# Decoder layer on one core: the weight split cut into six column blocks and moved, and the attention scores written as two 64-column matmuls instead of one of 128

## The chip, the cores and the metric

One NeuronCore of a Trainium2 chip runs the whole layer in one launch. The metric is the device time of that launch in microseconds (us); it is compared as the median of several runs. Besides, one execution was recorded by the hardware profiler, and all rows below come from that record. The engines are named PE (matmul; PEld is its weight load), DVE (vector), ACT (scalar), POOL (gpsimd) and SP (which issues the DMAs).

## The reference, cut to what matters

The layer is three residual blocks, each followed by a layer norm, on x of 32 sequences x 64 tokens x 512 channels: self-attention, cross-attention, and a feed-forward layer with signed weights. The change touches the self-attention alone:

```python
q = (x @ Wq).reshape(B, T, 32, 128)      # 32 query heads of size 128
k = (x @ Wk).reshape(B, T, 8, 128)       # 8 key/value groups
v = (x @ Wv).reshape(B, T, 8, 128)
q, k = rope(q), rope(k)
scores = einsum('bgrtd,bgsd->bgrts', q, k) * 128 ** -0.5   # 4 heads r to each group g
probs = softmax(where(causal, scores, -inf))
out = einsum('bgrts,bgsd->bgrtd', probs, v)
x = layernorm(x + out @ Wo + bo)
```

T is 64, so the scores of one sequence and one head are a 64 x 64 matrix over 128 channels.

## The kernel before, in words

The self-attention runs over 8 groups, and in each group over 4 chunks of 512 tokens (8 sequences): 32 passes, numbered n = 4 g + c. Every engine has its own instruction list, written by hand; the order in it is the order of the code, and engines meet at semaphores only. The function `iteration` exists once for each engine and writes one pass of it; `over_groups` writes group 0 out, loops over groups 1 to 6 in hardware, and writes group 7 out. Each pass also finishes the attention of the pass before, m = n - 1.

A pass on PE, in order: `project` for the keys (block j = 0) and the four query heads (j = 1 to 4), with `attention_a` (two times four transposes of the probabilities of pass m, line 342) after j = 3; the value projection (j = 5); `attention_b` (probabilities times values); four transposes of the values; four `out_project` of pass m; and last `score` (line 378). A projection is twelve matmuls: float32 operands are split into a high and a low part, so that high x high, low x high and high x low are summed (lines 331 to 333). The scores are not split: they are plain float32 matmuls, and the trace has two records for each. `score` writes, for each of 8 sequences and 2 pairs of heads, one matmul with 128 stationary columns (two heads x 64 tokens) and 64 moving columns: 16 matmuls, 32 records a pass. They go into two PSUM banks, and each bank has its own signal, `scored`.

DVE, in a pass: `shift(m)` (two mask additions out of PSUM, line 890; two row maxima, line 896; two subtractions, line 900), `times_cos` for j = 0 and 1 (line 880), `sums(m)` (line 908), `normalise_probs(m)` (line 918, which `attention_a` waits for), `times_cos` for j = 2 to 4 with `turn_low` after j = 3, the low parts of the mixed values (`mixed_low`), the low part of the values (`v_low`), and between them the additions of the output projections to the residual (`add`, line 944). ACT moves each projection's halves crosswise (`swap`, line 640), runs the exponentials (line 661) after the first swap, and makes the high parts. POOL multiplies by the sine and adds (`rotate`, lines 1198 and 1206).

The weights of a group come by DMA into one staging buffer, `stage`, first wqkv (128 x 4 x 768) and then wo, in turn. In the last chunk of a group (c = 3) DVE copies the next group's wqkv into `w_high` in one instruction (`split_w_high`, line 839, 128 x 3072), after the third `mixed_low` and once all projections of the pass are done; POOL then subtracts it from `stage` in one instruction (`split_w_low`, line 1186) after its rotations. PE waits for that ahead of the next group's first projection, and SP waits for it (`load_wo`) before it fills `stage` with wo. In the first chunk (c = 0) DVE copies wo at the end of the pass (`split_wo_high`, line 845), and POOL makes `wo_low` from it (line 1191). Only the first group's wqkv is split column block by block, at the start.

Of the kernel before, what the change touches and what calls it, by code (L numbers as in the profile page):

```python
# [29 lines left out]
ALU = mybir.AluOpType  # L30
ACT = mybir.ActivationFunctionType
AX_X = mybir.AxisListType.X
F32 = mybir.dt.float32
# [34 lines left out]
def decoder_layer(nc, x, ctx, wqkv, wo, attn_bo, consts, x_wq, x_bq, x_wk, x_bk, x_wv, x_bv,  # L68
                  x_wo, x_bo, f_w, f_bias, f_gate, f_in, f_out, out):
    outer = ExitStack()  # L70
    with outer:
# [168 lines left out]
        def _(sp):  # L240
# [9 lines left out]
                    sp.dma_start(bo_row, attn_bo.partition_broadcast(P)).then_inc(bo_loaded, 16)  # L250

            def load_wo(g):
                sp.wait_ge(w_low_done, g + PROJ_TILES)
                sp.dma_start(stage_wo, wo[g]).then_inc(wo_loaded, 16)

            def load_wqkv(g):
# [53 lines left out]
        def _(pe):  # L310
# [59 lines left out]
            def score(n, first):  # L370
                pe.wait_ge(rotated, ROPE_TILES * (n + 1))
                if not first:
                    pe.wait_ge(masked, 2 * n)
                for h in range(2):
                    for b in range(4 * h, 4 * h + 4):
                        for j in range(2):
                            col = (score_columns(b, j) % 8) * T
                            last = mm(ps[:, BANK_SCORE + h, col:col + T],  # L378
                                      q_rot[:, j, b, :, :].rearrange("p a t -> p (a t)"),
                                      k_rot[:, b * T:(b + 1) * T], start=True, stop=True)  # L380
                    last.then_inc(scored, 1)

            def attention_a(m):
# [9 lines left out]

            def iteration(n, g, c, first, last_group):
                m = n - 1
                if c == 0 and not first:
                    pe.wait_ge(w_low_done, g + PROJ_TILES)
                for j in range(ROPE_TILES):
                    if j == 0 and not first:
                        pe.wait_ge(v_low_done, n)  # L400
                    if j == 1 and not first:
                        pe.wait_ge(v_copied, n)
                    if j >= 2:
                        pe.wait_ge(cos_done, ROPE_TILES * n + j - 1)
                    if first and j < CHUNKS:
                        turn_x(j)
                    if first and j == 0:
                        pe.wait_ge(x_low_done, PAIRS)
                    if first:
                        pe.wait_ge(w_low_done, j + 1)  # L410
                    project(j, c)
                    if j == REP - 1 and not first:
                        attention_a(m)
                pe.wait_ge(cos_done, ROPE_TILES * n + REP)
                if first:
                    pe.wait_ge(w_low_done, PROJ_TILES)
                project(REP + 1, c)
                if not first:
                    attention_b(m)
                pe.wait_ge(cos_done, ROPE_TILES * n + ROPE_TILES)  # L420
                pe.wait_ge(v_copied, n + 1)
                for r in range(PAIRS):
                    last = nc.tensor.transpose(ps[:, BANK_PROJ, r * P:(r + 1) * P],
                                               v_turn[:, r * P:(r + 1) * P], ident)
                last.then_inc(v_turned, 1)
                if first:
                    pe.wait_ge(x_low_done, TILES)
                if last_group and c == CHUNKS - 1:
                    score(n, first)
                if not first:  # L430
                    if c == 0:
                        pe.wait_ge(wo_low_done, g)
                    if c == 1:
                        pe.wait_ge(wo_low_done, g + 1)
                    for r in range(PAIRS):
                        out_project(m, r)
                if not (last_group and c == CHUNKS - 1):
                    score(n, first)
# [388 lines left out]
        def _(dve):  # L827
# [4 lines left out]

                return v.tensor_tensor(dst, src, high, ALU.subtract)  # L833

            def split_w_high(g, n):
                dve.wait_ge(wqkv_loaded, 16 * g + 16)
                if n is not None:
                    dve.wait_ge(projected, PROJ_TILES * n)
                v.tensor_copy(w_high[:, :, :], stage[:, :, :]).then_inc(w_high_done, 1)

            def split_wo_high(g, n):
                dve.wait_ge(wo_loaded, 16 * g + 16)
# [223 lines left out]
            def iteration(n, g, c, first, last_group):  # L1066
# [2 lines left out]
                last_chunk = last_group and c == CHUNKS - 1  # L1069
                if not first:  # L1070
                    shift(m)
                times_cos(n, c, 0)
                if first:
                    split_x_low(1)
                times_cos(n, c, 1)
                if not first:
                    sums(m)
                    normalise_probs(m)
                for j in range(2, ROPE_TILES):
                    if first and j < CHUNKS:  # L1080
                        split_x_low(j)
                    times_cos(n, c, j)
                    if first and j == REP - 1:
                        add_bias(0)
                    if j == REP - 1 and not first:
                        turn_low(m)
# [6 lines left out]
                for b in range(2):  # L1093
                    rows = slice(b * T, (b + 1) * T)
                    last = low(v_low[rows, :, b, :], ps[rows, BANK_PROJ, :].rearrange("p (r d) -> p r d", r=PAIRS),
                               v_high[rows, :, b, :].bitcast(F32))
                last.then_inc(v_low_done, 1)
                if last_chunk:
                    dve.wait_ge(projected, ALL * PROJ_TILES)
                    first_stats(0)  # L1100
                    shift(n)
                if not first:
                    if first_group:
                        dve.wait_ge(biased, n * PAIRS)
                    add(m, mc, 0)
                    mixed_low(m, 2)
                    if c == CHUNKS - 1 and not last_group:
                        split_w_high(g + 1, n + 1)
                    add(m, mc, 1)
                    mixed_low(m, 3)  # L1110
                    if last_chunk:
                        sums(n)
                        normalise_probs(n)
                        dve.wait_ge(bias_loaded, BIASES)
                    add(m, mc, 2)
                    if last_chunk:
                        dve.wait_ge(small_loaded, SMALL)
                        sign_tile(0)
                    add(m, mc, 3)
# [61 lines left out]
        def _(pool):  # L1181
            gp = nc.gpsimd

            def split_w_low(g):
                pool.wait_ge(w_high_done, g + PROJ_TILES)
                gp.tensor_tensor(w_low[:, :, :], stage[:, :, :], w_high[:, :, :].bitcast(F32),
                                 ALU.subtract).then_inc(w_low_done, 1)

            def split_wo_low(g):
# [17 lines left out]
                                 ALU.add).then_inc(rotated, 1)  # L1207

            for j in range(PROJ_TILES):
                cols = slice(j * D, (j + 1) * D)  # L1210
                pool.wait_ge(w_high_done, j + 1)
                gp.tensor_tensor(w_low[:, :, cols], stage[:, :, cols], w_high[:, :, cols].bitcast(F32),
                                 ALU.subtract).then_inc(w_low_done, 1)

            def iteration(n, g, c, first, last_group):
                rotate(n, c, 0, first)
                for j in range(1, ROPE_TILES):
                    rotate(n, c, j, first)
                if c == CHUNKS - 1 and not last_group:
                    split_w_low(g + 1)  # L1220
                if c == 0:
                    split_wo_low(g)

# [129 lines left out]
```

## Time and profile before

| | us |
|---|---|
| median of 3 runs | 1344.92 (1344.59 to 1347.85) |
| the profiled execution, its own time | 1345.22 |
| its span, first to last instruction | 1343.4 |
| PE busy, share of the span | 94% |
| mean granted PE clock, share of full speed | 0.981 |

The span is what the trace covers; the 1.8 us between it and the execution's own time are around the first and last instruction. The 32 passes of the self-attention take the span up to about 1140 us, the cross-attention and the feed-forward layer the rest. A record of a matmul overlaps the next one's, so the time of a stretch on PE is read from start to start.

### The profile page before, as it was taken

The numbers are of one execution on the slowest core, as the hardware profiler recorded it, in microseconds if no ns is written. First come the engines' busy times: TensorE is split into PE (matmuls) and PEld (weight loads), VectorE is DVE, ScalarE is ACT, GpSimd is POOL, SyncE is SP. The second block draws the span as 40 slices with busy tenths as digits, with TensorE's granted clock in tenths as the row PEclk, the third lists the DMA queues.
The fourth block names the chain that finished last, engine by engine and source line by source line (L and its number), as shares of the span: only waits on it lengthen the run. The fifth ranks groups of instructions, "written<-read, shape, count | busy, mean of one in ns | idle before, by whom it ended". The sixth has DMA issues, their size and how long they took to land.

```text
span 1343.4 us, 23726 instructions
## 1 busy us (share of the span) xinstructions
PE 1268.9 (94%) x8928; PEld 1059.4 (79%) x8928; DVE 876.3 (65%) x1378; ACT 569.8 (42%) x994; POOL 642.2 (48%) x575
## 2 busy tenths in 40 slices
PE   7899999999999999999999999999999999788875
PEld 6788888888888888888888888888888887576664
DVE  6666765566566666666556656665566567889983
ACT  4434443344433444444444343443344445345552
POOL 5633543354335443545335533543354334357774
PEclk9899999999999999999999999999999999989996
DMA  6100110001000010001000100010000002001110
GB/s 216 50 1 1 36 48 0 1 32 37 10 0 24 7 47 0 0 31 47 0 0 31 47 0 0 31 47 0 0 32 0 1 1 60 32 27 59 57 37 36
DMA packets 12831, 36.47 MB, mean 27 GB/s; under 512 B 2737, under 2 KB 3377, under 8 KB 10849
## 3 DMA queue, kind: packets, MB, share of 16 engines
q1 hardware_dynamic: 12768, 35.61, 7.7%
q8 instruction: 43, 0.70, 0.2%
q14 instruction: 20, 0.16, 0.0%
HBM read 31.41 MB, written 4.19 MB: 27 GB/s over the span
## 4 chain that ended last, share of the span: by engine, by line
PE 69%; DVE 16%; issue 7%; POOL 5%; ACT 2%; DMA 0%; DVEq 0%; SPq 0%; POOLq 0%; ACTq 0%
PE ps L331 9%; PE ps L365 9%; PE ps L366 8%; PE ps L367 8%; PE ps L333 8%; PE ps L332 8%; PE ps L378 8%; DVE prob L918 4%; PE ps L355 2%; PE ps L356 2%; DVE row_sum L908 2%; ACT swapped L640 2%; DVE by_cos L880 2%; PE ps L342 2%; DVE stats L949 1%
## 5 line engine op out<-in xcount | busy, mean ns | idle before, releaser
L1198 POOL TENSOR_TENSOR swapped<-swapped,const 128x512 f32<-128x512 f32 x160 | 218.4, 1365 | 382.4 <-ACT swapped L640 379.9
L640 ACT ACTIVATE swapped<-ps 64x512 f32<-64x512 f32 x320 | 189.9, 594 | 493.1 <-PE ps L333 491.2
L331 PE MATMUL ps<-x_high,w_high 128*128 128x512 f32 x768 | 307.6, 401 | 1.5 <-DVE x_low L833 1.4
L333 PE MATMUL ps<-x_high,w_low 128*128 128x512 f32 x768 | 300.5, 391 | 0.0
L332 PE MATMUL ps<-x_low,w_high 128*128 128x512 f32 x768 | 300.5, 391 | 0.0
L365 PE MATMUL ps<-wo_high,o_high 128*128 128x512 f32 x512 | 206.3, 403 | 0.7 <-DVE o_low L833 0.7
L366 PE MATMUL ps<-wo_low,o_high 128*128 128x512 f32 x512 | 199.9, 390 | 0.0
L367 PE MATMUL ps<-wo_high,o_low 128*128 128x512 f32 x512 | 199.7, 390 | 0.0
L1206 POOL TENSOR_TENSOR q_rot<-by_cos,swapped 128x512 f32<-128x512 f32 x128 | 166.4, 1300 | 48.4 <-DVE by_cos L880 40.8
L880 DVE TENSOR_TENSOR by_cos<-ps,const 128x512 f32<-128x512 f32 x160 | 107.5, 686 | 105.0 <-ACT swapped L640 92.2
L331 PEld LDWEIGHTS ps<-x_high,w_high 128*128 128x128 f32 x768 | 144.9, 189 | 36.3 <-DVE by_cos L880 6.0
L333 PEld LDWEIGHTS ps<-x_high,w_low 128*128 128x128 f32 x768 | 144.7, 188 | 31.8
L332 PEld LDWEIGHTS ps<-x_low,w_high 128*128 128x128 f32 x768 | 144.9, 189 | 28.3
L944 DVE TENSOR_TENSOR resid<-ps,resid 128x512 f32<-128x512 f32 x128 | 88.5, 691 | 106.7 <-PE ps L367 105.7
L378 PEld LDWEIGHTS ps<-k_rot,q_rot 128*128 128x128 f32 x1024 | 121.6, 195 | 3.4 <-issue 1.0
L833 DVE TENSOR_TENSOR o_low<-ps,o_high 128x512 fp32r<-128x512 f32 x128 | 85.1, 686 | 59.1 <-ACT o_high L640 59.1
L378 PE MATMUL ps<-k_rot,q_rot 128*128 128x64 f32 x1024 | 120.3, 277 | 0.8 <-POOL q_rot L1206 0.8
L365 PEld LDWEIGHTS ps<-wo_high,o_high 128*128 128x128 f32 x512 | 96.1, 188 | 29.3 <-DVE o_low L833 10.9
L367 PEld LDWEIGHTS ps<-wo_high,o_low 128*128 128x128 f32 x512 | 96.2, 188 | 20.7
L366 PEld LDWEIGHTS ps<-wo_low,o_high 128*128 128x128 f32 x512 | 96.3, 188 | 17.8
L640 ACT ACTIVATE o_high<-ps 128x512 fp32r<-128x512 f32 x128 | 73.1, 597 | 75.1 <-PE ps L367 74.7
L833 DVE TENSOR_TENSOR pt<-ps,pt 64x512 fp32r<-64x512 f32 x128 | 88.2, 689 | 19.2 <-ACT pt L640 17.3
(107 smaller groups left out, 1769.3 us busy)
## 6 DMA issues: line engine op xcount, KB each, us to landing
stage<-in_wqkv SPq DMA_DIRECT2D x7, 1536.0 KB, 6.6
stage<-in_wo SPq DMA_DIRECT2D x8, 1024.0 KB, 4.8
resid<-in_x SPq DMA_DIRECT2D x4, 1024.0 KB, 12.3
ctx_t<-in_ctx SPq DMA_DIRECT2D x16, 256.0 KB, 2.8
out<-final SPq DMA_DIRECT2D x16, 256.0 KB, 2.0
stage<-in_wqkv SPq DMA_DIRECT2D x1, 1280.0 KB, 8.5
raw_w<-in_f_w SPq DMA_DIRECT2D x1, 1024.0 KB
stage<-in_wqkv SPq DMA_DIRECT2D x1, 256.0 KB, 3.8
```

Of the source, the lines that this page charges most:

```text
L331: mm(acc, w_high[:, k, cols], x_high[:, k, tok], start=(k == 0), stop=False)
L332: mm(acc, w_high[:, k, cols], x_low[:, k, tok], start=False, stop=False)
L333: last = mm(acc, w_low[:, k, cols], x_high[:, k, tok], start=False, stop=(k == KT - 1))
L365: mm(acc, o_high[:, r % 2, h, :], wo_high[:, h, :], start=(h == 0), stop=False)
L366: mm(acc, o_high[:, r % 2, h, :], wo_low[:, h, :], start=False, stop=False)
L367: last = mm(acc, o_low[:, r % 2, h, :], wo_high[:, h, :], start=False, stop=(h == REP - 1))
L378: last = mm(ps[:, BANK_SCORE + h, col:col + T], q_rot[:, j, b, :, :].rearrange("p a t -> p (a t)"), k_rot[:, b * T:(b + 1) * T], start=Tru ...
L640: return nc.scalar.activation(dst, src, ACT.Copy)
L833: return v.tensor_tensor(dst, src, high, ALU.subtract)
L880: v.tensor_tensor(by_cos[:, slot, :].rearrange("p (b t) -> p b t", t=T), ps[:, bank, :].rearrange("p (b t) -> p b t", t=T), cos.unsqueeze( ...
L1198: gp.tensor_tensor(part, part, sin.unsqueeze(1).to_broadcast([P, 8, T]), ALU.mult)\
L1206: gp.tensor_tensor(dst, by_cos[:, slot, :].rearrange("p (b t) -> p b t", t=T), part, ALU.add).then_inc(rotated, 1)
```

## The change

Three functions change, and the waits that go with them. `score` writes two matmuls where it wrote one: each takes one head (64 stationary columns) and writes it to its own half of the PSUM partitions; the place of `score` in the pass stays. `split_w_high` and `split_w_low` take a block number j and treat 128 columns of each of the four row blocks (128 x 512). DVE's six blocks stand in the pass c = 3 right behind `times_cos` of the same j (j = 0 to 4) and behind `v_low` (j = 5); POOL's six stand where its one stood. `w_low_done` counts six to a group, so that PE waits ahead of each projection of a pass c = 0 for its own block, and SP for the sixth.

```diff
             def load_wo(g):
-                sp.wait_ge(w_low_done, g + PROJ_TILES)
+                sp.wait_ge(w_low_done, PROJ_TILES * (g + 1))
...
                             col = (score_columns(b, j) % 8) * T
-                            last = mm(ps[:, BANK_SCORE + h, col:col + T],
-                                      q_rot[:, j, b, :, :].rearrange("p a t -> p (a t)"),
-                                      k_rot[:, b * T:(b + 1) * T], start=True, stop=True)
+                            for half in range(2):
+                                last = mm(ps[half * T:(half + 1) * T, BANK_SCORE + h, col:col + T],
+                                          q_rot[:, j, b, half, :], k_rot[:, b * T:(b + 1) * T],
+                                          start=True, stop=True)
...
-                if c == 0 and not first:
-                    pe.wait_ge(w_low_done, g + PROJ_TILES)
...
-                    if first:
-                        pe.wait_ge(w_low_done, j + 1)
+                    if c == 0:
+                        pe.wait_ge(w_low_done, PROJ_TILES * g + j + 1)
                     project(j, c)
...
-                if first:
-                    pe.wait_ge(w_low_done, PROJ_TILES)
+                if c == 0:
+                    pe.wait_ge(w_low_done, PROJ_TILES * (g + 1))
                 project(REP + 1, c)
...
-            def split_w_high(g, n):
+            def split_w_high(g, n, j):
+                cols = slice(j * D, (j + 1) * D)
                 dve.wait_ge(wqkv_loaded, 16 * g + 16)
-                if n is not None:
-                    dve.wait_ge(projected, PROJ_TILES * n)
-                v.tensor_copy(w_high[:, :, :], stage[:, :, :]).then_inc(w_high_done, 1)
+                dve.wait_ge(projected, PROJ_TILES * n + j + 1)
+                v.tensor_copy(w_high[:, :, cols], stage[:, :, cols]).then_inc(w_high_done, 1)
...
+                last_of_group = c == CHUNKS - 1 and not last_group
                 times_cos(n, c, 0)
...
+                if last_of_group:
+                    split_w_high(g + 1, n, 0)
                 times_cos(n, c, 1)
+                if last_of_group:
+                    split_w_high(g + 1, n, 1)
                 if not first:
                     sums(m)
                     normalise_probs(m)
...
                     times_cos(n, c, j)
+                    if last_of_group:
+                        split_w_high(g + 1, n, j)
...
                 last.then_inc(v_low_done, 1)
+                if last_of_group:
+                    split_w_high(g + 1, n, REP + 1)
...
                     mixed_low(m, 2)
-                    if c == CHUNKS - 1 and not last_group:
-                        split_w_high(g + 1, n + 1)
                     add(m, mc, 1)
...
-            def split_w_low(g):
-                pool.wait_ge(w_high_done, g + PROJ_TILES)
-                gp.tensor_tensor(w_low[:, :, :], stage[:, :, :], w_high[:, :, :].bitcast(F32),
+            def split_w_low(g, j):
+                cols = slice(j * D, (j + 1) * D)
+                pool.wait_ge(w_high_done, PROJ_TILES * g + j + 1)
+                gp.tensor_tensor(w_low[:, :, cols], stage[:, :, cols], w_high[:, :, cols].bitcast(F32),
                                  ALU.subtract).then_inc(w_low_done, 1)
...
                 if c == CHUNKS - 1 and not last_group:
-                    split_w_low(g + 1)
+                    for j in range(PROJ_TILES):
+                        split_w_low(g + 1, j)
```

## Rows read from the trace of the kernel before

**Rows 1.** The page's head and part 1: engine, busy us (share), instructions.

```profile
span 1343.4 us, 23726 instructions
PE 1268.9 (94%) x8928; PEld 1059.4 (79%) x8928; DVE 876.3 (65%) x1378; ACT 569.8 (42%) x994; POOL 642.2 (48%) x575
```

**Rows 2.** The page's part 4: the chain that ended last, share by engine.

```profile
PE 69%; DVE 16%; issue 7%; POOL 5%; ACT 2%; DMA 0%; DVEq 0%; SPq 0%; POOLq 0%; ACTq 0%
```

**Rows 3.** Timeline of PE (start us, us, line, xcount): one pass's scores and what follows.

```profile
359.61 3.68 PE L378 MATMUL ps<-k_rot,q_rot 128*128 128x64 f32 x32
363.10 0.48 PE L331 MATMUL ps<-x_high,w_high 128*128 128x512 f32 x1
```

**Rows 4.** Weight loads by line: duration in ns, least/median/most, first and last start.

```profile
L378 PEld LDWEIGHTS ps<-k_rot,q_rot x1024: 186/192/333, 38.7 to 1126.2; 128*128 128x128 f32 x171
...
L496 PEld LDWEIGHTS ps<-xk_turn,xq_turn x512: 129/135/228, 1156.8 to 1295.1; 64*64 64x64 f32 x171
```

**Rows 5.** Timeline of PE in the cross-attention: matmuls on 64 x 64 tiles.

```profile
1201.20 0.68 PE L485 MATMUL ps<-blocks,resid 64*64 64x64 f32 x32
1201.81 0.50 PE L592 MATMUL ps<-sign_w,u_high 128*128 128x512 f32 x1
...
1206.58 0.69 PE L496 MATMUL ps<-xk_turn,xq_turn 64*64 64x64 f32 x32
1207.09 0.65 PE L525 MATMUL ps<-xv,y 64*64 64x64 f32 x32
1207.56 0.61 PE L455 MATMUL ps<-ctx_t,blocks 64*64 64x256 f32 x8
```

**Rows 6.** Timeline of DVE, from a pass c = 0 into c = 1.

```profile
325.22 1.22 DVE L845 CAST wo_high<-stage 128x2048 fp32r<-128x2048 f32 x1
...
328.13 0.69 DVE L890 TENSOR_TENSOR prob<-ps,const 128x512 f32<-128x512 f32 x1 [1.09 <-PE ps L378]
...
329.92 2.32 DVE L900 TENSOR_TENSOR prob<-prob,row_max 128x512 f32<-128x512 f32 x2
...
334.90 0.69 DVE L880 TENSOR_TENSOR by_cos<-ps,const 128x512 f32<-128x512 f32 x1 [1.86 <-ACT swapped L640]
```

**Rows 7.** Timeline of POOL, the same stretch.

```profile
326.51 4.58 POOL L1191 TENSOR_TENSOR wo_low<-stage,wo_high 128x2048 fp32r<-128x2048 f32 x1 [14.01 <-DVE wo_high L845]
```

**Rows 8.** Timeline of ACT, the same stretch: first and second swap.

```profile
331.03 1.20 ACT L640 ACTIVATE swapped<-ps 64x512 f32<-64x512 f32 x2 [11.35 <-PE ps L333]
...
333.67 1.20 ACT L640 ACTIVATE swapped<-ps 64x512 f32<-64x512 f32 x2 [0.26 <-PE ps L333]
```

**Rows 9.** Timeline of PE, the same pass: the second four transposes.

```profile
339.97 0.66 PE L342 MATMUL ps<-const,prob 128*128 128x128 f32 x4 [0.46 <-DVE prob L918]
```

**Rows 10.** Timeline of DVE in a pass c = 3.

```profile
264.98 1.27 DVE L908 TENSOR_REDUCE row_sum<-prob 128x8 f32<-128x512 f32 x2
...
266.40 2.99 DVE L918 TENSOR_TENSOR prob<-prob,row_inv 128x512 f32<-128x512 f32 x2
...
283.35 1.75 DVE L839 CAST w_high<-stage 128x3072 fp32r<-128x3072 f32 x1
```

**Rows 11.** Timeline of POOL in the same pass c = 3.

```profile
264.48 1.29 POOL L1198 TENSOR_TENSOR swapped<-swapped,const 128x512 f32<-128x512 f32 x1
...
267.21 1.62 POOL L1198 TENSOR_TENSOR swapped<-swapped,const 128x512 f32<-128x512 f32 x1
```

**Rows 12.** The first group's block copies, by line: ns, least/median/most.

```profile
L865 DVE CAST w_high<-stage x6: 416/965/1515, 5.1 to 16.3; 128x512 fp32r<-128x512 f32 x6
```

**Rows 13.** Timeline of PE: the first pass's scores.

```profile
38.74 6.30 PE L378 MATMUL ps<-k_rot,q_rot 128*128 128x64 f32 x32 [0.84 <-POOL q_rot L1206]
```

**Rows 14.** Timeline of PE in the last pass: its third output projection.

```profile
1132.75 0.50 PE L365 MATMUL ps<-wo_high,o_high 128*128 128x512 f32 x1 [0.72 <-DVE o_low L833]
```

**Rows 15.** Windows (busy us and count by engine, PE clock, DMA, GB/s) around the first scores.

```profile
36.00:39.50 3.50, 1.42 (x11) 1.21 (x12) 1.19 (x2) 1.54 (x3) 1.26 (x1) 1.00 0.00 0
39.50:49.80 10.30, 10.30 (x39) 9.24 (x39) 7.03 (x9) 0.82 (x2) 4.55 (x1) 0.50 0.13 31
```

More of the change, by code:

```diff
@@ L1209, in _ @@
             for j in range(PROJ_TILES):
[L1210 to L1213, printed above, removed]
+                split_w_low(0, j)
             def iteration(n, g, c, first, last_group):
```

## The prediction

> **What bounds the kernel now.** I read the head of the page first: PE is busy for 94% of the span, no other engine for more than 65% [rows 1]. The chain of waits agrees, with 69% on PE, but leaves 16% to DVE [rows 2]; so I went to the timelines, to see where in a pass PE waits for DVE. In a pass it does so once: the second four transposes start after 0.46 us of idling for the normalised probabilities [rows 9]. So PE's own work sets the time of a pass, except at this point, where a chain through DVE ends last: second projection, its swap on ACT, `times_cos` 1, sums, normalisation, transposes. Whatever makes the chain up to the normalisation longer is paid in full; whatever makes PE's work outside it shorter is won in full.
>
> **The scores.** One pass's scores take from 359.61 to 363.10, 3.49 us for 32 records, 109 ns each [rows 3], for only 64 moving columns. I read this as the time of loading 128 stationary columns, since a load's record is 192 ns for 128 columns and 135 ns for 64 [rows 4]: half the columns, some 57 ns less. After the change there are 64 records a pass, each with half the load, on two tiles side by side. The trace has no 128 x 64 tile; the nearest on one side are the 64 x 64 tiles of the cross-attention, four of them in turn: 32 records in 0.47 us (1207.09 to 1207.56), 14.7 ns a record [rows 5]. With four tiles at work that is 58.8 ns for a record on its own tile, which fits the 57 ns. Two of those four tiles share their rows and differ in their columns, as the two new ones do. So I take 64 x 58.8 / 2 = 1.88 us. The change of tile costs 0.04 us on the way in (the first block of 64 x 64 takes 0.51 instead of 0.47) and 0.14 on the way out (0.61 from line 485 to the 128-column line 592) [rows 5]. Sum 2.06 us; a pass wins 3.49 - 2.06 = 1.43 us. Bounds: 64 x 14.7 ns = 0.94 us below, and above 64 records at the full 109 ns, 6.98 us. I stay with 1.88, as both readings of a 64-column load give it.
>
> Not all 32 passes win that. The first pass's scores run mostly at half clock, 6.30 us against 3.68 [rows 13]; there I take 1.43 x 6.30 / 3.68 = 2.4 us. In the last pass the scores stand ahead of the output projections, and PE already idles 0.72 us there for a chain of DVE's that starts ahead of the scores [rows 14]; what the scores give is waited away, so nothing. Gain: 30 x 1.43 + 2.4 = 45.3 us.
>
> **Where cover goes: the passes c = 1.** At the end of a pass c = 0 DVE copies wo, and POOL subtracts it from 326.51 to 331.09 [rows 7]. DVE's two subtractions of the row maximum (both operands in SBUF) become ready at 329.92, yet the two take 2.32 us and end at 332.24 [rows 6]: they stand until POOL is done at 331.09 and then need 0.58 us each. Now this is free, because ACT only ends the first swap at 332.23, and the second swap starts at 333.67 [rows 8], as in other passes. With shorter scores the projections start 1.43 us earlier, but POOL's subtraction does not: it hangs on the copy of wo, which comes ahead of the scores' end (325.22 [rows 6]). The mask of the second bank (now 328.13) and the maxima come earlier, at 328.7, and wait for 331.09 all the same. And the first swap now ends at 330.80, so POOL has its sine multiplication ready the moment its subtraction ends. The two engines then take turns, as in the normalisation of a pass c = 3 (below): first half to 331.67, POOL 1.29 us to 332.96, second half to 333.53, its exponential on ACT about 0.6 us, and the second swap, queued behind it on ACT, at 334.2. Without the hold it would start at 333.67 - 1.43 = 332.24. So the chain to the transposes is 1.96 us late, and PE with it. Seven passes (groups 1 to 7; in group 0 the clock is low and the projection too late to meet POOL): 13.7 us. Bounds: 0.7 us a pass if POOL does not get between the halves (the second exponential then ends at 332.95), 2.6 if one more POOL instruction does.
>
> **The weight split.** Seven copies of 1.75 us leave the end of the passes c = 3 [rows 10]; 42 blocks of 128 x 512 come, which at the start of the kernel took 416 to 1515 ns, median 965 [rows 12]: short when POOL is idle, long when it is not. Nothing but DVE's own order hides them.
> - Block 0 stands where DVE idles 1.86 us before `times_cos` 1 in another pass [rows 6]. Nothing.
> - Block 1 stands between `times_cos` 1 and the sums, in the chain. At 264.98, where the sums start now [rows 10], POOL is in a sine multiplication until 265.77 [rows 11]; then the copy, 0.42, to 266.2. Sums and reciprocals take 1.42 (264.98 to 266.40 [rows 10]): 267.6. POOL's next addition has meanwhile ended at about 267.5 and its next multiplication runs to 268.8; the two halves follow, to 269.95. Now they end at 266.40 + 2.99 = 269.39. Late by 0.6 us; bounds 0.1 (the copy meets no POOL) and 1.5 (the longest block). The present 2.99 us for two halves and POOL's 1.62 instead of 1.29 [rows 10, 11] show the turns that I counted with above.
> - Blocks 2 to 4 delay `times_cos` 3 and 4 and `turn_low`, for which PE has two projections of work left before it needs them. I take nothing; one block late would be 0.97 us a pass.
> - Block 5 stands behind `v_low`, ahead of the first addition and the third `mixed_low`. These end at 283.35 now, where the old copy starts [rows 10]; PE's third output projection waits for that `mixed_low`, and I take it to have no slack. POOL is then in the blocks of `w_low`, so the median 0.97 us; bounds 0.3 and 1.5.
>
> The copy that leaves gives nothing back: behind it DVE has only additions that PE does not wait for at once. Bound: 1.75 us a pass. POOL's six blocks cost what one did, begin at the end of its rotations instead of after the copy, and are done before the pass ends; the waits of PE ahead of each projection of c = 0 and SP's for the sixth block are met by then. Were they not, PE would stand with everything behind it. SP's load of wo only moves forward. Loss: 7 x (0.6 + 0.97) = 11.0 us.
>
> **Sum.** 45.3 - 13.7 - 11.0 = 20.6 us. From the profiled execution's 1345.2: 1324.6; the median of the runs is 0.3 lower: 1324.3.
>
> **The rivals.**
> - *The two engines do not meet.* POOL does not get between the halves, and the copies slip past POOL: 7 x 0.7 and 7 x 0.4 us lost instead. 45.3 - 7.7 = 37.6 us won: 1307. For it: the turns depend on 0.3 us of order. Against: the present trace shows them in every normalisation.
> - *Slower: the two column halves do not run side by side.* Then 64 x 58.8 ns = 3.76 us, with the change of tile 3.94: 0.45 us more than now, in 31 passes 14 us, and the blocks' 11.0 on top: 1370. At the full 109 ns a record it is 1464. From scores of about 3.1 us on (0.37 us won in 30 passes, 11 us) the blocks' price decides and the kernel is slower. For it: twice the instructions, and no such tile in the trace. Against: four tiles of 64 x 64 do overlap, two and two on the same rows [rows 5]. The Trainium skill (TensorE: Matmul & The Clock Gate, Part 3: Packing small matmuls — row/col tiling) has a rule that would bring this about: a weight load overlaps running matmuls only where the row group differs, and two column halves have the same rows. By that rule the time would be that of this rival; the 14.7 ns of rows 5 speak against it, as two row groups alone would not reach four at once.
> - *The longer stalls lower the clock.* In the passes c = 1 PE would idle some 2.4 us around the transposes. At the start of the kernel 1.42 us of work in 3.5 preceded a stretch at clock 0.50, so 1.2 GHz [rows 15], and the scores there cost 2.6 us more [rows 13]. Seven such stretches: 18 us, 1342. Against: dense work on both sides of the stall.
>
> **Chances.** Forecast 0.52, no meeting 0.25, clock 0.08, slower 0.08, and 0.07 for something between the last two and no change. A difference of under 0.3%, 4 us, can't be told from none. Faster 0.86, same 0.05, slower 0.09. The forecast's own range is 1312 to 1334 (0.7 to 2.6 us a pass in c = 1, 0.4 to 2.5 in c = 3); with the first rival inside and the clock's edge, 1304 to 1340.
>
> **What would show it.** Scores: 64 records in about 1.9 us, the next projection 2.06 us after their start; 3.9 or more would prove the second rival. Passes c = 2 and c = 0: 1.43 us shorter. Passes c = 1: no shorter than now, with the subtractions of line 900 longer than 3 us for two, and PE idle over 2 us at line 342. Passes c = 3: idle about 1 us at line 342, and an idle before the third output projection. A granted clock below 1 in the middle of the span would speak for the third rival.

## The result, and the profile after

The changed kernel takes 1369.46 us (median of 4 runs, 1367.59 to 1370.18) where the kernel before took 1345.15 (4 runs beside it): a ratio of 1.0165, with a 95% interval of 1.0149 to 1.0182. It became slower by 24 us, and 1324.3 had been forecast, 20.6 us faster. The profiled execution of it took 1369.39 us by its own time, with a span of 1367.6. Chips differ a little from one series of runs to the next (the kernel before had medians of 1345.15, 1349.6, 1347.11 and 1347.09 us), so the experiments below are compared by their ratio to the kernel before on the same chip.

From the page of the changed kernel: its head, part 1, its instruction queue and its chain by engine (columns as in [rows 1] and [rows 2]):

```profile
span 1367.6 us, 25938 instructions
PE 1244.8 (91%) x9952; PEld 1015.7 (74%) x9952; DVE 910.5 (67%) x1413; ACT 570.4 (42%) x994; POOL 648.4 (47%) x610
q8 instruction: 91, 1.49, 0.5%
PE 62%; DVE 19%; issue 10%; POOL 4%; ACT 4%; DMA 0%; DVEq 0%; SPq 0%; POOLq 0%; ACTq 0%
```

Against [rows 1, 2]: PE is busy 24.1 us less (1268.9 to 1244.8), and the span is 24.2 us longer. So PE's work shrank as it should, and PE idles 48 us more. In the chain "issue" rose from 7% to 10% and DVE from 16% to 19%. The mean granted clock fell from 0.981 to 0.966. PE has 1024 more matmuls and as many more weight loads: 32 of each in a pass. One line of the page before has no part in the forecast, that of the queue which brings instructions (packets, MB, share of 16 engines): it moved 91 packets now, and 43 in the kernel before:

```profile
q8 instruction: 43, 0.70, 0.2%
```

The view of waits names what PE idles for (columns: line, what it waited for, us in total, times, longest; line numbers of the changed kernel, where `score` is line 379):

```profile
PE ps L331 <- issue: 16.3, 5, 3.5
PE ps L331 <- DVE by_cos L881: 15.1, 8, 2.7
...
PE ps L342 <- DVE prob L919: 12.2, 28, 0.8
PE ps L365 <- DVE o_low L832: 11.2, 8, 2.1
...
PE ps L332 <- issue: 7.2, 5, 1.6
```

The second and the fourth line belong to the passes c = 1 and c = 3, where losses were forecast. The first and the last were not: ten stalls, 23.5 us, that wait for nothing the profile shows, in five places, two to a place.

To see where in the kernel these lie I took the start of each pass's scores from the timelines and the time from one to the next. A row "c = 0" is a time that ends with the scores of a pass c = 0.

| us between the starts of the scores | before | after |
|---|---|---|
| c = 0, groups 2 to 6 | 35.16 to 35.19 | 40.87, 41.02, 41.31, 41.12, 41.77 |
| c = 0, group 1; group 7 | 34.69; 35.02 | 34.10; 33.60 |
| c = 1, groups 2 to 6 | 35.16 to 35.20 | 35.58 to 35.63 |
| c = 1, group 1; group 7 | 35.19; 35.05 | 36.55; 36.50 |
| c = 2, groups 1 to 6 | 35.19 to 35.20 | 33.79 to 33.81 |
| c = 3, groups 2 to 6 | 35.33 to 35.37 | 35.66 to 35.74 |

The five bad passes are those of the hardware loop that come after a jump back: the loop runs over groups 1 to 6, so it jumps five times, into groups 2 to 6. Group 1 is entered from above and group 7 is written out; neither is longer than before. Group 7 wins 1.42 us there, as the passes c = 2 do, and group 1 0.59. The timeline of PE in the changed kernel around the first jump (start us, duration, engine, line, operands, [idle before <- releaser]):

```profile
287.55 2.09 PE L379 MATMUL ps<-k_rot,q_rot 128*64 128x64 f32 x64
293.09 0.79 PE L331 MATMUL ps<-x_high,w_high 128*128 128x512 f32 x1 [3.46 <-issue]
...
296.32 0.58 PE L332 MATMUL ps<-x_low,w_high 128*128 128x512 f32 x1 [1.16 <-issue]
```

The scores end at 289.63; the first projection of the next group starts 3.46 us later, runs four matmuls, and stops again for 1.16 us. The weights were not what it waited for. The six blocks of POOL's `w_low`, on the same kernel's timeline, begin at 275.11 and are done at 282.91, ten microseconds before:

```profile
275.11 7.80 POOL L1195 TENSOR_TENSOR w_low<-stage,w_high 128x512 fp32r<-128x512 f32 x6
```

And the clock falls behind the stall. The changed kernel's windows (the last three columns are the granted clock, the DMA share and GB/s):

```profile
284.00:287.00 3.00, 3.00 (x14) 2.47 (x14) 0.69 (x1) 0.00 (x0) 0.00 (x0) 1.00 0.94 336
...
292.00:295.00 3.00, 1.91 (x4) 1.49 (x5) 0.76 (x2) 0.00 (x0) 0.00 (x0) 0.55 0.03 5
295.00:300.00 5.00, 3.84 (x12) 2.91 (x11) 0.00 (x0) 0.26 (x1) 0.00 (x0) 0.58 0.00 0
300.00:328.00 28.00, 27.54 (x134) 22.66 (x133) 16.38 (x24) 14.41 (x25) 13.15 (x10) 1.00 0.01 1
```

After 3.46 us of idling the projections run close to the lower of the two levels (0.55 and 0.58 of 2.4 GHz) until about 300, and their records are 0.63 us long instead of 0.39. This pass is 7.1 us longer than the 33.8 us that a pass c = 0 takes without the stall (e3 below): 4.6 us are the two stalls, and 2.5 are left for the clock.

### The profile page after: what moved, and what is told of

Read it like the earlier page. It is cut to its first block, busy times and chain, and to the rows that moved or that the text cites. A ratio compares the mean times of both kernels' runs of the same rounds, so it can differ in the third digit from the quotient of the medians.

```text
span 1367.6 us, 25938 instructions
## 1 busy us (share of the span) xinstructions
PE 1244.8 (91%) x9952; PEld 1015.7 (74%) x9952; DVE 910.5 (67%) x1413; ACT 570.4 (42%) x994; POOL 648.4 (47%) x610
## 4 chain that ended last, share of the span: by engine, by line
PE 62%; DVE 19%; issue 10%; POOL 4%; ACT 4%; DMA 0%; DVEq 0%; SPq 0%; POOLq 0%; ACTq 0%
PE ps L331 9%; PE ps L332 8%; PE ps L333 8%; PE ps L365 8%; PE ps L366 7%; PE ps L367 7%; PE ps L379 4%; DVE prob L919 4%; PE ps L355 2%; PE ps L356 2%; DVE row_sum L909 2%; ACT swapped L639 2%; PE ps L342 2%; DVE stats L950 1%; DVE w_high L840 1%
## 5 line engine op out<-in xcount | busy, mean ns | idle before, releaser
L331 PE MATMUL ps<-x_high,w_high 128*128 128x512 f32 x768 | 314.8, 410 | 33.0 <-issue 16.3
L332 PE MATMUL ps<-x_low,w_high 128*128 128x512 f32 x768 | 307.1, 400 | 7.2 <-issue 7.2
L333 PE MATMUL ps<-x_high,w_low 128*128 128x512 f32 x768 | 306.8, 399 | 0.0
L331 PEld LDWEIGHTS ps<-x_high,w_high 128*128 128x128 f32 x768 | 148.4, 193 | 74.7 <-DVE by_cos L881 22.5
L333 PEld LDWEIGHTS ps<-x_high,w_low 128*128 128x128 f32 x768 | 148.6, 194 | 40.8 <-issue 8.5
L332 PEld LDWEIGHTS ps<-x_low,w_high 128*128 128x128 f32 x768 | 148.7, 194 | 29.6
L832 DVE TENSOR_TENSOR v_low<-ps,v_high 64x512 fp32r<-64x512 f32 x64 | 44.1, 689 | 77.9 <-ACT v_high L639 77.4
L639 ACT ACTIVATE v_high<-ps 64x512 fp32r<-64x512 f32 x128 | 75.9, 593 | 28.0 <-PE ps L422 26.9
```

What stands on the lines that cost most here:

```text
L331: mm(acc, w_high[:, k, cols], x_high[:, k, tok], start=(k == 0), stop=False)
L332: mm(acc, w_high[:, k, cols], x_low[:, k, tok], start=False, stop=False)
L333: last = mm(acc, w_low[:, k, cols], x_high[:, k, tok], start=False, stop=(k == KT - 1))
L639: return nc.scalar.activation(dst, src, ACT.Copy)
```

## The experiments

Two theories stood at first. **F:** PE's instruction list in the loop has become longer than what stays ready across the jump back, so it is fetched anew at each jump. **W:** PE stands at its waits for the blocks of `w_low`, which the trace records as nothing.

### e1: the scores alone; e2: the weight split alone

e1 is the kernel before with the new `score`, e2 the changed kernel with the old one:

```diff
-                            last = mm(ps[:, BANK_SCORE + h, col:col + T],
-                                      q_rot[:, j, b, :, :].rearrange("p a t -> p (a t)"),
-                                      k_rot[:, b * T:(b + 1) * T], start=True, stop=True)
+                            for half in range(2):
+                                last = mm(ps[half * T:(half + 1) * T, BANK_SCORE + h, col:col + T],
+                                          q_rot[:, j, b, half, :], k_rot[:, b * T:(b + 1) * T],
+                                          start=True, stop=True)
```

> The kernel before with the 64-column scores alone; the weight split stays one copy at the end of the pass c = 3. Theory F (fetch): the longer PE loop body is fetched anew at each jump back of the hardware loop, so the first pass of groups 2 to 6 is some 41 us long here too; 1345 - 45 (scores) + 14 (passes c = 1) + 5 (PE waits about 0.7 us for the whole w_low, 7 times) + 37 (5 jumps at 7.4 us) = 1356 us. Theory W (waits): the long first pass comes from the weights split in blocks, which this kernel does not have; 1319 us.

> The changed kernel with the 128-column scores of before, so the split in blocks alone. Theory F: no long first pass, since the PE loop body has its old length; 1345 + 11 (blocks 1 and 5 in the passes c = 3) = 1356 us, range 1348 to 1360. Theory W: the first pass of groups 2 to 6 stays 6 to 7 us longer; 1385 to 1395 us.

Measured: e1 1365.41 us, ratio 1.0137 (1.0098 to 1.0176); e2 1359.25, ratio 1.0078 (1.0061 to 1.0094). In e1 the first passes of groups 2 to 6 take 41.51, 42.49, 41.38, 42.20 and 43.03 us and the instruction queue moves 91 packets; in e2 they take 35.24 and the queue moves 43. So the stall comes with the 64 additional PE instructions of the scores, and the waits for the blocks have no part in it: W falls. e1 came out 9 us above the 1356 expected: the kernel before is 4.5 us slower on this chip, and the five first passes average 42.1 us, where some 41 were expected. The two kernels also part the other two costs: e1 has the longer passes c = 1 (35.6 us in groups 1 to 6) but c = 3 of only 33.9 to 34.0, and e2 has c = 1 of 35.2 as before but c = 3 of 37.07. The split by itself costs 10.5 us (0.0078 of 1349.6), and the passes c = 3 account for it: 37.07 instead of 35.35 us, seven times 1.7, so 12 us in the profiled executions.

### e3 and e4: PE's list written out

e3 is the changed kernel and e4 the kernel before, each with this edit; the other engines keep their loop:

```diff
-            with eng.Fori(1, G - 1) as g:
-                for c in range(CHUNKS):
-                    iteration(g * CHUNKS + c, g, c, False, False)
+            if eng is nc.tensor:
+                for g in range(1, G - 1):
+                    for c in range(CHUNKS):
+                        iteration(g * CHUNKS + c, g, c, False, False)
+            else:
+                with eng.Fori(1, G - 1) as g:
+                    for c in range(CHUNKS):
+                        iteration(g * CHUNKS + c, g, c, False, False)
```

> The changed kernel with PE's instruction list written out for all groups instead of looping over groups 1 to 6; the other engines loop as before. Theory F: there is no jump back, so no long first pass: 1369 - 37 = 1332 us, and some 4 us less if written-out passes save 0.17 us each as they do in group 7; 1326 to 1334. Theory W: nothing moves, 1365 to 1370.

> The kernel before with PE's list written out in the same way: the control for the last one. Theory F: its loop showed no stall, so it wins only the 0.17 us that a written-out pass is shorter, 24 times: 1341 us, 1338 to 1345. Theory W: the same.

Measured: e3 1337.27 us, ratio 0.9917 (0.9900 to 0.9933); e4 1348.55, ratio 0.9995 (0.9986 to 1.0005). With no jump on PE the stalls are gone, all first passes of groups 2 to 6 take 33.79, and the change is faster than the kernel before by 0.8%. The same edit does nothing for the kernel before, whose loop did not stall; the gain expected there was wrong: the passes of groups 1 to 6 take the same 35.2 looped and written out, and those of group 7 are as short as before (35.0). e3 came out 3 us above its expected range, which had counted 4 us for the same gain, on a chip where the kernel before took 1349.6. In its trace the passes c = 1 of groups 2 to 6 take 36.6 us, 1.0 more each than in the changed kernel; a low clock goes with them (below). The waits of PE in e3 (columns as above; its lines are five further down) have no "issue" among the larger ones:

```profile
PE ps L336 <- DVE by_cos L886: 15.3, 8, 2.9
...
PE ps L370 <- DVE o_low L837: 12.4, 8, 2.1
PE ps L347 <- DVE prob L924: 12.2, 23, 0.8
```

### e5, e9 and e10: the kernel before with a longer loop

These are the kernel before with nothing but waits added to PE's looped passes, on a signal that has been there since the start. Counted in instructions they are 64 a pass in e5, 32 in e9 and 8 in e10. The edit of e10 writes 16 waits a pass, four behind each of four output projections, and by the count below two of them make one instruction; e9 writes 16 and e5 32 where it has 4.

```diff
                     for r in range(PAIRS):
                         out_project(m, r)
+                        if not isinstance(n, int):
+                            for _ in range(4):
+                                pe.wait_ge(const_loaded, 16)
```

> The kernel before, with 64 waits more a pass on PE in the looped groups alone, all on a signal that came at the start of the kernel: as many instructions more in the loop body as the 64-column scores bring (256), with no work and no change of tile. Theory F (fetch, by the length of PE's loop body): the first pass of groups 2 to 6 is 5 to 7 us longer, PE idles ahead of its first projection without a releaser, and the instruction queue moves about 90 packets instead of 43; 1370 to 1385 us against 1345 to 1350. Rival T (the stall comes from the jump back right behind matmuls on half tiles): nothing but the waits' own issue, under 3 us in all.

> The kernel before with 32 waits more a pass on PE in the looped groups, half of those of the padded kernel before this one (128 more in the loop body instead of 256). Theory F, if what decides is whether the whole body still lies ready: either the full long first pass of some 41 to 42 us in groups 2 to 6 (1375 us), or none at all (1345 to 1350). Rival (the stall grows with the body's length): half of it, first passes of about 38 us, 1360.

> The same with 8 waits more a pass (32 more in the loop body). Theory F: as the last one, all or nothing; if that one stalls and this one does not, the limit lies between 32 and 128 instructions above the body of before. Rival (growth with length): first passes of about 36 us, 1350 to 1353.

Measured: e5 1379.38 us, ratio 1.0243 (1.0226 to 1.0261); e9 1380.42, ratio 1.0247 (1.0216 to 1.0277); e10 1377.65, ratio 1.0226 (1.0196 to 1.0256). The page of e10 (head, and the instruction queue) and its timeline of PE at the first jump:

```profile
span 1376.8 us, 23918 instructions
...
q8 instruction: 88, 1.44, 0.4%
```

```profile
289.23 3.68 PE L378 MATMUL ps<-k_rot,q_rot 128*128 128x64 f32 x32
294.98 0.79 PE L331 MATMUL ps<-x_high,w_high 128*128 128x512 f32 x1 [2.07 <-issue]
...
298.74 0.59 PE L332 MATMUL ps<-x_low,w_high 128*128 128x512 f32 x1 [1.70 <-issue]
```

The head counts 192 executed instructions more than [rows 1], 32 in each of six turns of the loop. That is enough: two stalls at the same two lines as in the changed kernel, first passes of groups 2 to 6 of 41.41, 42.89, 41.94, 41.53 and 41.44 us, and the other passes as they were. Four and eight times as many (e9: 43.07, 42.09, 41.56, 41.53, 42.73; e5: 41.43, 42.86, 41.92, 41.63, 41.39) cost hardly more. So the price does not grow with the length: it is all or nothing, paid once the loop is too long. Of matmuls and loads the body holds 1440 records in the kernel before (360 a pass) and 1696 in the changed one; with its waits I count about 1,530 and 1,790 instructions, and about 1,560 in e10. The limit lies between 1,530 and 1,560 for this loop; the runs around it all start the loop at the same place in the list, so the length and the place are not told apart. The scores of e5, e9 and e10 are the old ones, so the half tiles ahead of the jump are not the cause.

The queue says what is done at a jump. From the first jump to near the end of the loop, the kernel before, and then the changed kernel and e10 (in a window of the trace of each; 284 to 1005, 284 to 1030 and 284 to 1005 us):

```profile
q8 instruction: 1, 0.02, 0.0%
```

```profile
q8 instruction: 46, 0.75, 0.4%
```

```profile
q8 instruction: 44, 0.72, 0.4%
```

One packet in 721 us against 46 and 44: before, the loop ran for five turns from what was already there, now some nine packets come with every turn. At the changed kernel's first jump one packet starts in each of the two stalls (windows 289.6 to 293.1 and 293.1 to 296.4 us):

```profile
q8 instruction: 1, 0.02, 2.5%
```

```profile
q8 instruction: 1, 0.02, 2.5%
```

The rest of the nine come spread over the turn, without a stall. That the packets carry PE's list can be read from e4, where that list alone is longer, by five bodies, and no jump is left on PE. Its page has 28 packets more than the 43 of the kernel before:

```profile
q8 instruction: 71, 1.16, 0.4%
```

The Trainium skill (Runtime: NRT & Kernel Launch, Instruction fetch mechanics) states that a taken branch to a target outside the current two-page window (a page is a block of instructions) has to fetch the target's page before execution goes on, and that sequential code is fetched ahead. The traces agree with both where the body is long: the jumps stall (3.46 and 1.16 us), and the written-out list of e3, six times as long, does not. The same section gives 2048 instructions for PE's store; by my count bodies of 1,560 and 1,790 already stall, so here the measurement decides.

### e6, e7 and e8: the other two costs, and a version that beats both

All three start from e3. e6 cuts POOL's `wo_low` into four instructions. e7 moves block 1 behind the normalisation and block 5 behind the third `mixed_low`. e8 takes the four instructions of e6, puts DVE's copy of the weights back to one instruction at its old place, and keeps POOL's six blocks:

```diff
-                gp.tensor_tensor(wo_low[:, :, :], stage_wo, wo_high[:, :, :].bitcast(F32),
-                                 ALU.subtract).then_inc(wo_low_done, 1)
+                for h in range(REP):
+                    last = gp.tensor_tensor(wo_low[:, h, :], stage_wo[:, h, :], wo_high[:, h, :].bitcast(F32),
+                                            ALU.subtract)
+                last.then_inc(wo_low_done, 1)
```

```diff
                 times_cos(n, c, 1)
-                if last_of_group:
-                    split_w_high(g + 1, n, 1)
                 if not first:
                     sums(m)
                     normalise_probs(m)
+                if last_of_group:
+                    split_w_high(g + 1, n, 1)
...
                 last.then_inc(v_low_done, 1)
-                if last_of_group:
-                    split_w_high(g + 1, n, REP + 1)
...
                     mixed_low(m, 2)
+                    if last_of_group:
+                        split_w_high(g + 1, n, REP + 1)
```

> The changed kernel, PE's list written out, and POOL's wo_low in four instructions of 128x512 instead of one of 128x2048. Theory L (turns of the two engines): DVE's subtractions of the row maximum wait for a quarter at most, so the two end before the second swap is due, and the passes c = 1 fall from 36.6 to 33.8 to 34.2 us, with no lower clock in them: 1337 - 7 x 2.6 = 1319. Rival: the passes c = 1 are long for another reason (the copy of wo on DVE): 1335 to 1339.

> The changed kernel, PE's list written out, with DVE's block 1 moved behind the normalisation and block 5 behind the third mixed_low. Theory: these two blocks are what the passes c = 3 pay; they fall from 35.7 to about 34.0 us: 1337 - 7 x 1.7 = 1325. Rival: the six blocks' sum on DVE is what is paid, wherever they stand: 1335 to 1339.

> A version meant to be faster: 64-column scores, PE's list written out, DVE's copy of the weights whole and where it was before the change, POOL's w_low in six blocks with PE's waits for each, and POOL's wo_low in four pieces. All passes 33.6 to 34.1 us: 1337 - 7 x 2.6 - 7 x 1.8 = 1306 us, 1302 to 1312. If the passes c = 1 or c = 3 keep their length, 1319 to 1325.

Measured: e6 1315.92 us, ratio 0.9769 (0.9752 to 0.9785); e7 1321.59, ratio 0.9811 (0.9782 to 0.9840); e8 1304.17, ratio 0.9693 (0.9676 to 0.9711). e6 takes the passes c = 1 of groups 1 to 6 from 36.55 to 36.60 us in e3 to 33.88 to 33.94. e7 takes the passes c = 3 from some 35.7 to 34.1. e8 has both, and is 3.1% faster than the kernel before. So each of the two costs that the forecast had named can be taken away by itself, without touching the scores.

## Why the prediction was wrong

Passes by kind, the change in us between the starts of the scores summed over all of them; the forecast's column follows from its own steps:

| part of the span | forecast | measured |
|---|---|---|
| ahead of the first scores | 0 | +1.4 |
| c = 0, groups 2 to 6 (5 passes) | -7.2 | +30.2 |
| c = 0, groups 1 and 7 | -2.9 | -2.0 |
| c = 1 (8) | +1.3 | +3.8 |
| c = 2 (8) | -11.4 | -10.9 |
| c = 3 (7), without the last pass | +1.0 | +1.6 |
| last pass's start; from its scores to the end | -1.4; 0 | -1.4; +1.6 |
| sum, before rounding | -20.6 | +24.2 |

**The step that failed.** It is the one on the scores: "After the change there are 64 records a pass". It priced the additional records by their time on the array and put all else that they bring at nothing, without a reason; that there are twice as many instructions came up in one rival, as an argument that they might not overlap. What 64 more PE instructions in each of four looped passes do to the loop itself was given no cost and no bound. Of the 44.8 us between forecast and result, 37 lie in the five passes behind a jump: 37.1 us by their sum against the same passes of e3 (206.1 - 5 x 33.8). e3, e1 and e10 show the cause from three sides: without the jump it is gone, with the scores alone it is there, and with 32 idle instructions in the old loop it is there too. The forecast's one statement on passes c = 0, "1.43 us shorter", held only where no jump comes ahead (33.8 us in e3).

**Its range.** The bounds that stand beside the range, 0.7 to 2.6 and 0.4 to 2.5 us a pass, add up to 1307 to 1335 us, not to 1312 to 1334. Neither has a term for the jump.

**The scores themselves: right.** On the timeline of PE in the changed kernel 64 records take 2.02 us from the start of the scores to the next projection, where [rows 3] had 3.49 and 2.06 was forecast:

```profile
364.01 2.09 PE L379 MATMUL ps<-k_rot,q_rot 128*64 128x64 f32 x64
366.03 0.50 PE L331 MATMUL ps<-x_high,w_high 128*128 128x512 f32 x1
```

The passes c = 2 fell by 1.39 us (forecast 1.43) and the first scores from 6.06 to 3.37 us, start to start: 2.7 won, forecast 2.4. The rival "slower" gave 1370, almost the measured time, by a mechanism that did not occur, so its number was luck: the column halves do run side by side. The records start in pairs, 6 to 7 ns apart, and one pair follows the other every 58 ns; that is 31.6 ns a record over the whole block, where one after the other they were to take 58.8 ns each. The rule of the Trainium skill that it leaned on (TensorE: Matmul & The Clock Gate, Part 3: Packing small matmuls — row/col tiling), that a load overlaps only where the row group differs, does not agree with these rows.

**Passes c = 1: the size was near, the place was not.** The loss against a pass c = 2 is 1.80 us (35.59 - 33.79), forecast 1.96. DVE, POOL and ACT of the changed kernel do as worked out, each on its own timeline (the subtractions, `wo_low`, the second swap):

```profile
332.66 4.63 DVE L901 TENSOR_TENSOR prob<-prob,row_max 128x512 f32<-128x512 f32 x2
337.21 0.68 DVE L881 TENSOR_TENSOR by_cos<-ps,const 128x512 f32<-128x512 f32 x1
```

```profile
330.44 4.61 POOL L1200 TENSOR_TENSOR wo_low<-stage,wo_high 128x2048 fp32r<-128x2048 f32 x1 [14.01 <-DVE wo_high L846]
335.01 1.73 POOL L1207 TENSOR_TENSOR swapped<-swapped,const 128x512 f32<-128x512 f32 x1
```

```profile
337.32 0.63 ACT L660 ACTIVATE prob<-prob 128x512 f32<-128x512 f32 x1 [1.06 <-DVE prob L901]
337.98 1.20 ACT L639 ACTIVATE swapped<-ps 64x512 f32<-64x512 f32 x2
```

POOL's `wo_low` runs from 330.44 to 335.05. The subtractions start in it, at 332.66, and end at 337.29 ([rows 6] had 2.32 us for the two), with POOL's multiplication taking its turn between the halves. The forecast then followed the chain by way of ACT's second swap to the transposes. PE meets it earlier: `times_cos` 0 is queued on DVE behind the subtractions, and the third projection waits for it. The timeline of PE:

```profile
337.94 0.50 PE L331 MATMUL ps<-x_high,w_high 128*128 128x512 f32 x1 [1.77 <-DVE by_cos L881]
```

At line 342, where over 2 us of idling was to be seen, it idles 0.19 us in this pass. The size came near all the same, as both paths hang on the end of the same subtractions. In e6, with `wo_low` in four, both subtractions take 2.57 us while POOL is at work, and POOL needs 5.95 instead of 4.6 us (DVE's and POOL's timelines of e6):

```profile
320.13 2.57 DVE L906 TENSOR_TENSOR prob<-prob,row_max 128x512 f32<-128x512 f32 x2
```

```profile
317.91 5.95 POOL L1206 TENSOR_TENSOR wo_low<-stage,wo_high 128x512 fp32r<-128x512 f32 x4 [14.06 <-DVE wo_high L851]
```

Group 0 was to be exempt and is not: the time into its pass c = 1 fell from 38.79 us in e3 to 36.05 in e6.

**The rival on the clock: right in part, off in size.** In the changed kernel the passes c = 1 of groups 1 and 7, and in e3 those of groups 1 to 6, take 36.5 to 36.6 us instead of 35.6. A window of e3 right behind such a stall (columns as above; 1.79 us of idling end at 330.34):

```profile
331.00:335.00 4.00, 4.00 (x12) 3.12 (x11) 3.40 (x7) 0.57 (x1) 3.31 (x3) 0.57 0.47 190
```

The clock is at 0.57 for some 4 us, and the pass 1.0 us longer; 2.6 had been put on it. Behind the jumps, at stalls that the forecast did not have, a low clock cost about that much (2.5 us). Dense work before and after the stall, which the forecast held against this rival, did not prevent it. That the changed kernel pays this in two passes and e3 in six I cannot explain.

**Passes c = 3: sum a little short, parts exchanged.** A pass is 1.92 us longer than a pass c = 2 (35.71 - 33.79); in the kernel before it was 0.16 longer (35.35 - 35.19), so the blocks cost about 1.76, where 0.6 + 0.97 were forecast. DVE's blocks 1 and 5 and PE's two waits, from the timelines of the changed kernel:

```profile
407.45 1.08 DVE L840 CAST w_high<-stage 128x512 fp32r<-128x512 f32 x1
408.44 1.27 DVE L909 TENSOR_REDUCE row_sum<-prob 128x8 f32<-128x512 f32 x2
409.63 0.31 DVE L913 RECIPROCAL row_inv<-row_sum 128x8 f32<-128x8 f32 x2
409.87 2.25 DVE L919 TENSOR_TENSOR prob<-prob,row_inv 128x512 f32<-128x512 f32 x2
...
424.85 1.62 DVE L840 CAST w_high<-stage 128x512 fp32r<-128x512 f32 x1
```

```profile
411.57 1.26 PE L342 MATMUL ps<-const,prob 128*128 128x128 f32 x8 [0.56 <-DVE prob L919]
...
427.85 0.50 PE L365 MATMUL ps<-wo_high,o_high 128*128 128x512 f32 x1 [1.50 <-DVE o_low L832]
```

Block 1 took 1.08 us and not 0.42, but the normalisation then met POOL once less, 2.25 us instead of the 2.99 of [rows 10], so PE idles 0.56 us, and 0.46 of that it also did in a pass c = 3 of the kernel before (at 269.44). So block 1 cost 0.1, its lower bound, and not 0.6. Block 5 met POOL's blocks and took 1.62 us, above the 0.97 and above its bound of 1.5, and nearly all of that is PE's idling of 1.50. Group 1 shows the other case: there block 5 took 0.43 us, PE idles 0.32, and the pass takes 34.50. e7, which moved these two blocks, took some 1.6 us from the passes c = 3.

**Cost next to nothing, as said:** blocks 0 and 2 to 4 (e7 leaves them where they are, and its passes c = 3 are within 0.4 us of its passes c = 2, of which 0.28 are one wait of PE for `times_cos`), POOL's six blocks, the waits of PE and SP on them (e3's first passes take 33.79), and the gain in the last pass, which is waited away (the output projections wait 2.09 us for DVE there, 0.72 in [rows 14]). The 1.4 us ahead of the first scores and the 1.6 behind the last ones need not come from the change: in the profiled runs of all kernels here the first scores start between 38.5 and 40.6 us, and the rest takes 220.4 to 225.0, whatever the edit (e4: 40.1 and 222.2; e8: 38.5 and 220.4).

## What to carry to other kernels

Before adding instructions to PE's hardware loop, look at the packets of the instruction queue over the loop's turns: if there are next to none, the loop runs from what is held, and an edit that lengthens it can cost a fixed price at every jump (7 us here, with 32 instructions as with 256), which no row of the kernel before shows; then write the list out or keep the body as short. A gain on the engine that sets the time also changes whom the others meet: work out the next overlap of DVE and POOL, and cut the longer instruction into pieces (2.7 us a pass here). And a rival that gives the measured time has not thereby happened: only its own row can say so.

## What the runs showed of the hardware that was not expected

- A PE loop of about 1,530 instructions by my count ran five jumps with one packet of instructions fetched in 721 us; 32 instructions more brought 44 packets, two stalls at each jump (2.07 and 1.70 us in e10) and a granted clock near half behind them. The packets are PE's: e4, with PE's list alone made longer, moves 71 instead of 43, without a stall. One packet starts in each of the two stalls of the changed kernel's first jump, and the later ones of a turn bring none. Whether the length alone sets the limit stays open.
- The six groups in a straight list on PE, six times that length (e3, e4), ran with no such stall; looped and written-out passes take the same 35.2 us in the kernel before.
- Two 64-column tiles on the same rows give 31.6 ns a record, against 109 ns for one tile of 128 columns [rows 3] and 14.7 ns for four of 64 x 64 [rows 5].
- An idle time of PE of under 2 us between dense stretches was followed by a granted clock of 0.57 in some passes and not in others.
